# Attention plus mixture of experts on eight cores: rows gathered through a list of row numbers, 256-row expert blocks with resident weights, layer-norm transposes on TensorE

**Profile.** One profiled execution on the slowest core, in us unless ns is written; L12 is line 12 of the kernel. 1 busy time (PEld: TensorE's weight loads), 2 busy tenths in 40 slices (PEclk: granted clock), 3 DMA queues, 4 the chain that ended last, 5 costly groups with the idle time before them and its releaser, 6 DMA issues.

```text
span 4328.0 us, 55777 instructions; the slowest of 8 cores (4292.8 to 4328.0 us)
## 1 busy us (share of the span) xinstructions
PE 3914.1 (90%) x20642; PEld 1944.3 (45%) x20642; DVE 1298.7 (30%) x1610; ACT 1876.8 (43%) x2211; POOL 469.8 (11%) x531
## 2 busy tenths in 40 slices
PE   1228999999999984999999999999999999999978
PEld 1213444444444431555555555555555555555523
DVE  4426777777777661000000000000000000000046
ACT  5605888888888883222222222222222222222223
POOL 1025000000000000101101110110111010010033
PEclk9969999999999997999999999999999999999989
DMA  9998999999999999766766766776676676667389
GB/s 199 196 296 204 115 116 115 116 117 115 113 117 112 116 113 178 247 230 214 247 220 222 233 229 221 233 238 222 219 248 217 229 235 226 223 227 241 124 255 316
DMA packets 306852, 849.53 MB, mean 196 GB/s; under 512 B 136545, under 2 KB 152929, under 8 KB 276834
## 3 DMA queue, kind: packets, MB, share of 16 engines
q0 software_dynamic: 125360, 705.68, 66.5%
q1 hardware_dynamic: 181234, 140.29, 13.2%
HBM read 863.47 MB, written 232.26 MB: 253 GB/s over the span
## 4 chain that ended last, share of the span: by engine, by line
PE 57%; another core or an unknown queue 28%; DMA 6%; issue 3%; POOL 2%; DVE 1%; ACT 1%; SPq 1%; DVEq 0%; POOLq 0%; ACTq 0%
PE psH L660 28%; PE psO L675 28%; DMA cxT<-ctx_scr 1%; PE psS L704 1%; DMA xt<-x 1%; DMA w_scr<-w 1%; DMA xn_scr<-xh 1%; DMA W1r<-w_scr,idxw 1%; DMA xo<-x 1%; DMA xnT<-xh 1%; POOL w_scr L448 1%; POOL w_scr L443 1%; POOL xs_scr L432 0%; ACT xnf L743 0%
## 5 line engine op out<-in xcount | busy, mean ns | idle before, releaser
L771 ACT ACTIVATE hb<-psH,bt 128x384 bf16<-128x384 f32 x928 | 539.3, 581 | 1903.5 <-PE psH L660 1903.5
L660 PE MATMUL psH<-xsT,W1r 128*128 128x384 bf16 x7424 | 1226.7, 326 | 52.3 <-DMA W1r<-w_scr,idxw 52.3
L755 ACT ACTIVATE exp<-psS,cst 128x1024 bf16<-128x1024 f32 x1024 | 1139.2, 1114 | 292.4 <-PE psS L612 270.1
L675 PE MATMUL psO<-W2r,hb 128*128 128x512 bf16 x5568 | 1220.5, 379 | 0.0
L660 PEld LDWEIGHTS psH<-xsT,W1r 128*128 128x128 bf16 x7424 | 726.6, 98 | 546.0 <-issue 55.3
L675 PEld LDWEIGHTS psO<-W2r,hb 128*128 128x128 bf16 x5568 | 544.8, 98 | 644.7
L1011 DVE TENSOR_TENSOR ysb<-psO,bt 128x1024 bf16<-128x1024 f32 x87 | 106.6, 1225 | 2352.6 <-PE psO L675 2352.6
L626 PE MATMUL psA<-exp,vaug 128*128 128x512 bf16 x2048 | 608.5, 378 | 41.6 <-ACT exp L755 27.5
L612 PE MATMUL psS<-Qbuf,Kbuf 128*128 128x512 bf16 x2048 | 609.3, 379 | 3.5 <-issue 3.5
L992 DVE RECIPROCAL rec<-psA 64x256 f32<-64x256 f32 x256 | 437.1, 1733 | 109.6 <-PE psA L626 105.5
L612 PEld LDWEIGHTS psS<-Qbuf,Kbuf 128*128 128x128 bf16 x2048 | 198.5, 97 | 247.4 <-issue 8.2
(11 more groups left out here) (115 smaller groups left out, 1456.8 us busy)
## 6 DMA issues: line engine op xcount, KB each, us to landing
w_scr<-w POOLq DMA_DIRECT2D x64, 2048.0 KB, 159.3
xs_scr<-zrow SPq DMA_DIRECT2D x1, 22272.0 KB, 72.0
ys_scr<-ysb SPq DMA_DIRECT2D x29, 768.0 KB
xt<-x POOLq DMA_DIRECT2D x32, 512.0 KB, 8.0
xo<-x SPq DMA_DIRECT2D x32, 512.0 KB
out<-ot SPq DMA_DIRECT2D x32, 512.0 KB
xn_scr<-xh SPq DMA_DIRECT2D x32, 256.0 KB, 4.7
stg<-xn_scr POOLq DMA_DIRECT2D x32, 256.0 KB
```

The costliest lines, as they stand in the source:

```text
L660: mm = pe.matmul(psH[n % NPH][:, 0:BLK], W1r[c % 3][:, dt * 1024 + ft * 128: dt * 1024 + (ft + 1) * 128], xsT[k % 2][:, dt * BLK:(dt + 1) ...
L675: mm = pe.matmul(psO[rt][:, half * 512:(half + 1) * 512], hb[c % 3][:, ft * BLK + rt * 128: ft * BLK + (rt + 1) * 128], W2r[c % 3][:, ft * ...
L755: act.activation(exp_sb[n % 3][:], psS_[n % 2][:], AF.Exp, bias=cst[:, 1:2]).then_inc(a_exp, 1)
L771: act.activation(hb[c % 3][:, ft * BLK:(ft + 1) * BLK], psH[n % NPH][:, 0:BLK], AF.Relu, bias=bt[k % 2][:, f:f + 1]).then_inc(a_h, 1)
```

**Starting point.**

- median of 3 runs: 4329.63 us
- lowest: 4327.79 us
- the profiled execution: 4329.54 us, span of its slowest core 4328.0 us
- busy PE, ACT, DVE, POOL: 90%, 43%, 30%, 11% of the span
- rows in blocks: 29 blocks of 384 = 11136

**Task.**

```python
xn = layernorm(x)                                   # x: 16 x 2048 x 1024
q, k, vv = heads(xn @ Wq.T), heads(xn @ Wk.T), heads(xn @ Wv.T)      # 16 heads of 64
scores = q k^T + q R^T + u k^T + v R^T              # R: relative sin/cos table
s = softmax(scores) vv @ Wo.T + bo
weights, sel = top_k(xn @ Wg, 2)                    # 8 experts, 2 per row
h = relu(xn @ W1[e] + b1[e]); out_e = h @ W2[e] + b2[e]              # D_FF = 4096
g = silu(sum over the two chosen experts of softmax(weights) * out_e)
return x + s * g
```

**Patch.** Blocks have 256 rows instead of 384 (39 blocks, 9984 rows). The rows themselves are no longer scattered: their numbers are (4 bytes each, into tok_scr), the list is loaded as idxt, and each block's rows are gathered from xn_scr into xg and transposed from there. W1 and W2 have four buffers each, one for each quarter of an expert; where a block has the same expert as the one before, the gather's index lies out of bounds, and it moves nothing. All transposes of layer norm are on TensorE, with a copy from PSUM on DVE. The x tiles are loaded on SP's queue with four buffers, the projection weights on GpSimd's. The fill of xs_scr with zeros goes; a fill of the list of row numbers takes its place.

```diff
-BLK = 384
+BLK = 256
 RT = BLK // 128
...
-            xnT3 = xnT.ap().rearrange("p (dt t) -> p dt t", dt=NDT)
-
+            sp.dma_start(out=tokid[:], in_=tokid_d).then_inc(d_cst_sp, 16)
+
+            def x_load(g):
+                if g >= 4:
+                    sp.wait_ge(a_xnf, g - 3)
+                sp.dma_start(out=xt[g % 4][:], in_=x_d[g * 128:(g + 1) * 128, :]).then_inc(d_x[g % 4], 16)
+
+            for g in range(4):
+                x_load(g)
             for g in range(NTT):
                 sp.wait_ge(a_xh, g + 1)
-                sp.dma_start_transpose(out=xnT3[:, :, g * 128:(g + 1) * 128], in_=xh[g % 3][:]).then_inc(d_hiT[g % 3], 16)
                 sp.dma_start(out=xn_hbm[g * 128:(g + 1) * 128, :], in_=xh[g % 3][:]).then_inc(d_xn[g % 3], 16)
-
+                if g + 4 < NTT:
+                    x_load(g + 4)
+
+            sp.wait_ge(v_cst, 1)
+            sp.dma_start(out=tok_hbm.rearrange("(p r) o -> p (r o)", p=128), in_=ztok[:]).then_inc(d_fill, 16)
...
-            sp.wait_ge(v_cst, 1)
-            sp.dma_start(out=xs_hbm.rearrange("(r p) d -> p r d", p=128),
-                         in_=zrow.ap().unsqueeze(1).to_broadcast([128, XROWS // 128, D])).then_inc(d_fill, 16)
...
+                if U == 4:
+                    sp.wait_ge(d_sc, 16 * 2 * NTT)
+                    sp.dma_start(out=idxt[:], in_=tok_hbm.rearrange("(r p) o -> p (r o)", p=128),
+                                 allow_slow_non_contiguous=True).then_inc(d_tok, 16)
...
             def xs_load(k):
+                sp.wait_ge(d_xg[k % 2], 32 * (k // 2 + 1))
                 if k >= 2:
                     sp.wait_ge(t_f, 32 * (k - 1))
-                sp.dma_start_transpose(out=xsT[k % 2].ap().rearrange("p (dt t) -> p dt t", dt=NDT),
-                                       in_=xs_hbm[k * BLK:(k + 1) * BLK, :]).then_inc(d_xsT[k % 2], 16)
+                for r in range(RT):
+                    sp.dma_start_transpose(
+                        out=xsT[k % 2].ap().rearrange("p (dt t) -> p dt t", dt=NDT)[:, :, r * 128:(r + 1) * 128],
+                        in_=xg[k % 2][:, r * D:(r + 1) * D]).then_inc(d_xsT[k % 2], 16)
...
-            def x_load(g):
-                if g >= 3:
-                    gp.wait_ge(a_xnf, g - 2)
-                gp.dma_start(out=xt[g % 3][:], in_=x_d[g * 128:(g + 1) * 128, :]).then_inc(d_x[g % 3], 16)
-
-            for g in range(12):
-                x_load(g)
...
+            for w_sb_, w_d_ in ((wkT_b, wkT_d), (wqT_b, wqT_d)):
+                gp.wait_ge(a_xnf, 4)
+                gp.dma_start(out=w_sb_.ap().rearrange("p (dt n) -> p dt n", dt=NDT),
+                             in_=w_d_.rearrange("(dt p) n -> p dt n", p=128)).then_inc(d_cst_gp, 16)
...
+            gp.wait_ge(a_xnf, 20)
             gp.dma_start(out=wvbf_hbm, in_=wvT_d).then_inc(d_wvbf, 16)
...
-            def stage(g):
-                gp.wait_ge(d_xn[g % 3], 16 * (g // 3 + 1))
-                if g >= 4:
-                    gp.wait_ge(d_sc[g % 4], 32 * (g // 4))
-                gp.dma_start(out=stg[g % 4][:], in_=xn_hbm[g * 128:(g + 1) * 128, :]).then_inc(d_stg[g % 4], 16)
-
-            for g in range(3):
-                stage(g)
             for g in range(NTT):
-                gp.wait_ge(d_stg[g % 4], 16 * (g // 4 + 1))
-                gp.indirect_dma_start(out=xs_hbm, out_offset=bass.IndirectOffsetOnAxis(ap=pos1[:, g:g + 1], axis=0),
-                                      in_=stg[g % 4][:], in_offset=None).then_inc(d_sc[g % 4], 16)
-                gp.indirect_dma_start(out=xs_hbm, out_offset=bass.IndirectOffsetOnAxis(ap=pos2[:, g:g + 1], axis=0),
-                                      in_=stg[g % 4][:], in_offset=None).then_inc(d_sc[g % 4], 16)
-                if g + 3 < NTT:
-                    stage(g + 3)
+                gp.indirect_dma_start(out=tok_hbm, out_offset=bass.IndirectOffsetOnAxis(ap=pos1[:, g:g + 1], axis=0),
+                                      in_=tokid[:, g:g + 1], in_offset=None).then_inc(d_sc, 16)
+                gp.indirect_dma_start(out=tok_hbm, out_offset=bass.IndirectOffsetOnAxis(ap=pos2[:, g:g + 1], axis=0),
+                                      in_=tokid[:, g:g + 1], in_offset=None).then_inc(d_sc, 16)
...
+            def x_gather(k):
+                if k >= 2:
+                    gp.wait_ge(d_xsT[k % 2], 32 * (k // 2))
+                for r in range(RT):
+                    gp.indirect_dma_start(out=xg[k % 2][:, r * D:(r + 1) * D], out_offset=None, in_=xn_hbm,
+                                          in_offset=bass.IndirectOffsetOnAxis(ap=idxt[:, RT * k + r:RT * k + r + 1], axis=0),
+                                          ).then_inc(d_xg[k % 2], 16)
+
+            wlim = gp.to_reg(NE * 4 * 128 - 1)
+
             def w1_gather(c):
-                if c >= 3:
-                    gp.wait_ge(t_f, 8 * (c - 2))
-                if c % 4 == 0:
-                    k = c // 4
+                k, fq = c // 4, c % 4
+                if fq == 0:
                     if k >= 2:
                         gp.wait_ge(a_h, 32 * (k - 1))
                         gp.wait_ge(v_y, RT * (k - 1))
                     gp.indirect_dma_start(out=bt[k % 2][:], out_offset=None, in_=btab_d,
                                           in_offset=bass.IndirectOffsetOnAxis(ap=idxb[:, k:k + 1], axis=0),
                                           ).then_inc(d_bt[k % 2], 16)
-                gp.indirect_dma_start(out=W1r[c % 3][:], out_offset=None, in_=w1_hbm,
+                if k >= 1:
+                    gp.wait_ge(t_f, 8 * (c - 3))
+                gp.indirect_dma_start(out=W1r[fq][:], out_offset=None, in_=w1_hbm,
                                       in_offset=bass.IndirectOffsetOnAxis(ap=idxw[:, c:c + 1], axis=0),
-                                      ).then_inc(d_w1[c % 3], 16)
+                                      bounds_check=wlim, oob_is_err=False).then_inc(d_w1[fq], 16)
 
             def w2_gather(c):
-                if c >= 3:
-                    gp.wait_ge(t_s2, RT * (c - 2))
-                gp.indirect_dma_start(out=W2r[c % 3][:], out_offset=None, in_=w2_hbm,
+                k, fq = c // 4, c % 4
+                if k >= 1:
+                    gp.wait_ge(t_s2, RT * (c - 3))
+                gp.indirect_dma_start(out=W2r[fq][:], out_offset=None, in_=w2_hbm,
                                       in_offset=bass.IndirectOffsetOnAxis(ap=idxw[:, c:c + 1], axis=0),
-                                      ).then_inc(d_w2[c % 3], 16)
+                                      bounds_check=wlim, oob_is_err=False).then_inc(d_w2[fq], 16)
 
...
+            gp.wait_ge(d_tok, 16)
+            x_gather(0)
             w1_gather(0)
             w1_gather(1)
-            w2_gather(0)
+            x_gather(1)
             for c in range(2, NCH):
                 w1_gather(c)
-                w2_gather(c - 1)
+                w2_gather(c - 2)
+                if c % 4 == 3 and c // 4 + 2 < NBLK:
+                    x_gather(c // 4 + 2)
+            w2_gather(NCH - 2)
             w2_gather(NCH - 1)
...
+            def hi_transpose(g):
+                pe.wait_ge(a_xh, g + 1)
+                if g >= 2:
+                    pe.wait_ge(v_hi, g - 1)
+                for dt in range(NDT):
+                    tr = pe.transpose(psX[g % 2][:, dt * 128:(dt + 1) * 128], xh[g % 3][:, dt * 128:(dt + 1) * 128], ident[:])
+                tr.then_inc(t_hi, 1)
+
+            hi_transpose(0)
             lo_transpose(0)
             for g in range(NTT):
                 if g + 1 < NTT:
+                    hi_transpose(g + 1)
                     lo_transpose(g + 1)
-                pe.wait_ge(d_hiT[g % 3], 16 * (g // 3 + 1))
+                pe.wait_ge(v_hi, g + 1)
...
             def s1(c):
                 k = c // 4
                 if c % 4 == 0:
-                    pe.wait_ge(d_xsT[k % 2], 16 * (k // 2 + 1))
-                pe.wait_ge(d_w1[c % 3], 16 * (c // 3 + 1))
+                    pe.wait_ge(d_xsT[k % 2], 16 * RT * (k // 2 + 1))
+                pe.wait_ge(d_w1[c % 4], 16 * (k + 1))
                 for ft in range(8):
                     n = c * 8 + ft
                     if n >= NPH:
                         pe.wait_ge(a_h, n - NPH + 1)
                     for dt in range(NDT):
                         mm = pe.matmul(psH[n % NPH][:, 0:BLK],
-                                       W1r[c % 3][:, dt * 1024 + ft * 128: dt * 1024 + (ft + 1) * 128],
+                                       W1r[c % 4][:, dt * 1024 + ft * 128: dt * 1024 + (ft + 1) * 128],
...
+                if g >= 1:
+                    v.wait_ge(t_hi, g)
+                    v.tensor_copy(xnT3[:, :, (g - 1) * 128:g * 128],
+                                  psX[(g - 1) % 2].rearrange("p (dt t) -> p dt t", dt=NDT)).then_inc(v_hi, 1)
                 v.tensor_tensor(xl[g % 2][:], xnf[g % 2][:], xh[g % 3][:], ALU.subtract).then_inc(v_xl, 1)
...
```

(113 more changed lines are left out.)

**Estimate beforehand.** Different things end each stage; the expert stage is bound by PE. From 4330 us, less 45 (routing), 80 (attention and conversion moving ahead) and 245 (expert stage), is 3960 us; predicted 3955 us, range 3880 to 4030.

**Outcome.** Faster: a run takes 3.4% less time than it did.

The changed kernel is faster, by much less than forecast: the ratio of its time to the kernel's before is 0.966 (95% interval 0.961 to 0.972). Its profiled execution took 4179.06 us, with a span of 4177.5 us on the slowest core (4329.54 and 4328.0 us before). The forecast was 3955 us, 3880 to 4030. Executions in which one die ran at a clearly lower granted clock and the time rose by several per cent are left out of every comparison here.

A forecast was written before the change was run, and what follows sets the result against it.

The forecast's parts named there:

- the one on the front half: Before the expert stage: routing saves 45 us, then attention and weight conversion both move ahead by another 80 us.
- routing 45 us shorter: Layer norm and routing: with 32 DMA transposes off the queues, routing ends near 190 us instead of 234.49, saving 45 us.
- the 80 us credited for the fill and the staging: Between routing and conversion: without zero fill and staging, about 80 us remain of 161; attention and conversion gain 80 us.
- The narrow first matmul: Expert stage, first matmul: 9984 of 256 columns at 0.111 us each, 1108 us.
- The second: Expert stage, second matmul: 4992 at 0.219 us each, 1094 us.
- the forecast had 245: Expert stage, bound by PE: 39 blocks of 256, 9984 rows instead of 11136, save 245 us over both matmuls.
- The strongest rival: Expert stage: first matmul stays at 0.165 us, costing 1650 us, total about 4500 us; slower was given 0.03.
- Few stalls: Expert stage: weights reloaded once per expert cannot use the bandwidth up; no gain allowed for that and few stalls expected.
- Layer norm and routing: First stage: 4.46 us a tile undisturbed, DMA waits relieved, weight loads still crowding x loads; end near 190 us.
- attention and the conversion end nearly level: Before the expert stage: the conversion runs through all of attention and ends level with it at about 1675 us.

**Why the prediction was wrong.**

**What made the kernel faster.** The expert stage did. With 256-row blocks there are 9984 rows in place of 11136. Per chunk (one block against a quarter of an expert's hidden width), the first matmul went from 10.40 to 6.99 us and the second from 10.36 to 6.91 us; on the slowest cores the stage went from 2410 us (1709.4 to 4119.2) to 2221 us (1756.6 to 3977.3). Because that stage began 47 us later than before, 151 us were left of it, with 9 us from the last stage: 3.4% in the ratio, where the forecast had 8.7%.

**The step that failed** was the one on the front half: with routing 45 us shorter, and with no zero fill and no staging, attention and conversion would both move ahead, some 125 us in all, so that the expert stage would begin near 1584 us; it began at 1756.6. The causes did go: routing ended 30 us earlier, and PE began the value projection, attention's first work, at 197 us instead of 290. But attention then took 1503 us in place of 1367, because the new way of passing row numbers stopped it twice.

- *GpSimd's run of 64 indirect transfers without a wait.* While it issued them, 1.23 us apart from 205 to 283 us, PE's signals reached the other engines of cores 0 to 3 up to some 20 us late each time, and the first exp came about 75 us later there than on the other die. With a wait after each scatter the standstill went on all cores. It stayed with rows of 64 bytes instead of 4, and with the scatters' transfers queued behind 16 MB of conversions. Issued in the middle of attention, some 150 us before the transfers themselves ran, the same run cost cores 4 to 7 a like pause there. So the run of issues is the cause. How it delays PE's signals stays open (the profile models the ends of matmuls, so the matmuls may themselves have ended late), and so does why it hits one die in a run. The kernel before also issued 64 scatters, but with waits for staged rows between them.
- *The load of the list.* Its 9984 pieces of 4 bytes, among the conversion's traffic, took 235 us for 39 KB, and the store of ctx_buf behind it on SP's queue held DVE, and with it PE, for 63 us. Read in 128 pieces, it landed in 38 us and attention ended 60 us earlier on the slowest core: 4117.6 us against 4177.5. The Trainium skill, "DMA: Bandwidth & Descriptors", "Rules for kernel authors", says that a transfer whose last dimension is not contiguous becomes one descriptor per element; the 9984 pieces and the drop from 235 to 38 us with 128 pieces agree. The same page, "SWDGE vs HWDGE vs iDMA", says that GpSimd's and SP's transfers use different queues inside each DMA engine, served in turn; by that a small piece can wait behind a conversion's large one each time. The trace fits that: spread evenly over 16 DMA engines, 235 us are 0.38 us for each piece, while from 600 to 960 us a packet of SP's queue took 0.03 us and one of GpSimd's queue 0.29 us on average. No run here took the conversion away, so that it is the reason is not shown.

The load of the list is in the diff and could have been priced as new work: the forecast counted what the row numbers saved and gave the load no term at all. The delay of PE's signals stood in no row of the trace before.

The same step was also too generous without the standstills. Attention had begun 56 us after routing, so the 80 us credited for the fill and the staging were not there for it to gain. The conversion began 106 us earlier but ended only 67 us earlier, at 1606 us instead of 1673 (core 5, with the list read in 128 pieces): it ran for 1318 us instead of 1278, and why stays open. On the four cores of that run without the first standstill, the expert stage began at 1650 to 1658 us, behind the conversion, and not at 1584.

**The terms that held.** The narrow first matmul was expected at 0.111 us and took 6.99 us per 64, 0.109. The second was expected at 0.219 and took 6.91 per 32, 0.216. On core 0, which had no weight to wait for, the expert stage took 2170 us, 240 less than the 2410 before; the forecast had 245. The strongest rival, that a 256-column matmul would not go below 0.165 us, did not happen.

**The terms that were a little off.** "Few stalls" for weights was too kind for the slowest cores. Each odd core waited at changes of expert. On core 1, 18.5 us are put down to waits for W2 and 20.2 more to waits that the profile can't name, and the stage took 51 us longer than on core 0. Layer norm and routing ended at 204 us, not 190: the tiles ran at 4.47 us, as forecast, but single waits for x (16.4 and 23.9 us) and for the store of xn (19.5 us) remained.

**The sum.** 4179 less 3955 is 224 us. Along attention, the path that ended last, the two standstills are 75 and 63 of them, the expert stage on core 1 56 (2221 in place of 2165) and routing 15; some 15 more are the start of attention, credited with more than it could gain. As far as the runs show, the slowest core would have been above the range, 3880 to 4030, without either standstill too: with the list read in 128 pieces, cores 4 to 7, which the run of scatters did not stop, took 4024.5 to 4071.8 us, two of them inside the range. With the scatters moved into the middle of attention, and so with the conversion begun 80 us earlier, cores 0 to 3 took 3962.4 to 4050.7 us, again two of four inside.

**What lies behind the standstills.** They can't simply be added back, because the conversion stands behind them: in the changed kernel it ended near 1600 us on all cores. With the scatters spread four at a time over the conversion, attention ended at 1551 to 1578 us on all cores, but the conversion, stretched by them, ended later, and the kernel took 4163.9 us. That attention and the conversion end nearly level, which the forecast read from the trace before, held on cores 4 to 7 (attention at 1614 to 1636 us); it limits what either alone can give.

**What to carry to other kernels.**

A change that shrinks data (row numbers in place of rows) must be priced by the number of pieces and of issues, not by bytes, and each new transfer must be followed along its queue to what stands behind it and who waits for that. When two chains end level, as attention and the conversion do here, a gain in one is worth only what the other allows, and a repair that slows the other can return all of it. Look at all cores before averaging: here one die's standstill set the time, and the view of the cores showed it in one line.

**What the runs showed of the hardware that was not expected.**

A run of 64 indirect transfers issued by GpSimd 1.23 us apart delayed PE's signals to DVE and ACT by up to some 20 us at a time, about 75 us in all, on the cores of one die; with a wait after each, there was no such delay. Where the same transfers landed more than 100 us after their issue, among conversions, PE had one more wait of 8 to 34 us on most cores of both dies. A scatter of 128 row numbers of 4 bytes, awaited singly, took 4.4 to 5.6 us (64 in 276 to 352 us).

After these pauses PE came back slow. The view by stretches on core 1 (stretch, its length; busy us and count of PE, PEld, DVE, ACT, POOL; granted clock of PE, DMA share, GB/s):

```profile
205.00:300.00 95.00, 16.85 (x68) 8.02 (x68) 8.36 (x20) 0.00 (x0) 68.46 (x72) 0.57 0.17 4
```

The granted clock was 0.57 on average there, nearer to 1.2 than to 2.4 GHz. Eight matmuls of 512 columns took 3.53 us at 270.66, where core 5, without the pause before them, took 1.89 us.

A gather whose indices all lie out of bounds still costs GpSimd its issue: the 156 W1 gathers took 0.99 us each, whether they moved 2 MB or nothing. The DMA traffic of the slowest core fell from 849.53 to 462.72 MB.
